# The first mean weight split in two chunks, and unread products ahead of TensorE's first real one, in a four-layer graph kernel

### What is the reference?

```python
def _L0_gnn_ref(x, adj, W):
    deg = jnp.sum(adj, axis=-1, keepdims=True)
    agg = jnp.einsum('bij,bjf->bif', adj, x) / jnp.maximum(deg, EPS)
    cat = jnp.concatenate([x, agg], axis=2)
    out = jnp.einsum('bnf,of->bno', cat, W)
    return jax.nn.relu(out)
...
x = _layernorm(x + _L0_gnn_ref(x, adj, L0_gnn_W), axis=-1)
x = _layernorm(x + _L1_gnn_ref(x, adj, ...), axis=-1)            # attention, weights adj * exp(q k)
x = _layernorm(x + _L2_gnn_ref(x, nodemask, adj, adj, ...), axis=-1)  # 8 heads, mixed with adj
x = _layernorm(x + _L3_gnn_ref(x, adj, ...), axis=-1)            # three hops over the graph
```

### Which lines change?

ScalarE's high copy of the mean weight, and VectorE's low part of it, are each made in two instructions of one row chunk, with a count after each (`first_hi`, `first_lo`). TensorE's first group of products waits per chunk for `first_lo`, and no longer for the count of the whole weight and the ones columns. Ahead of it TensorE issues eleven fp32 products of the identity with itself into `bank_A`, which `pA` later starts anew; nobody reads them.

```diff
+            def warm_start(count):
+
+                pe.wait_ge(S["ident"], 3)
+                for _ in range(count):
+                    pe.matmul(bank_A[:, 0:128], ident[:], ident[:], start=True, stop=True)
...
-            def mean_weights(g):
-
+            def mean_weights(g, first=False):
                 for c in range(C):
+                    if first:
+                        pe.wait_ge(S["first_lo"], c + 1)
                     mm = product3(bank_of(f"m{g}")[:], node_part("m", c, g), part(Wm, every, c), c == 0, c == C - 1)
                 return mm
...
-            def do_mW0(n):
-                mean_weights(0).then_inc(S["mW0"], 1)
+            def do_mW0(n, first=False):
+                mean_weights(0, first).then_inc(S["mW0"], 1)
...
-            pe.wait_ge(S["weights_lo"], WEIGHT["loM"]); pe.wait_ge(S["mXlo"], 1); do_mW0(1)
-            pe.wait_ge(S["weights_lo"], WEIGHT["loM"]); do_mW1(1, edge=True); pA(); pe.wait_ge(S["mAlo"], 1); do_mA0(1)
...
+            warm_start(11); pe.wait_ge(S["mXlo"], 1); do_mW0(1, first=True); do_mW1(1, edge=True); pA(); pe.wait_ge(S["mAlo"], 1)
...
             def hiM():
                 act.wait_ge(S["in_m"], 16 * LOADS["m"])
-                copy(Wm[0][:], wm_in)
+                for c in range(C):
+                    copy(Wm[0][:, c], wm_in[:, c]).then_inc(S["first_hi"], 1)
                 act.wait_ge(S["ident"], 3)
                 copy(my[0][:, :, D:D + 2], ones[:].rearrange("p (g n) -> p g n", g=G)).then_inc(S["weights_hi"], 1)
...
             def loM():
-                low(Wm, wm_in, every, "hiM")
+                for c in range(C):
+                    dve.wait_ge(S["first_hi"], c + 1)
+                    dve.tensor_tensor(Wm[1][:, c], wm_in[:, c], as_f32(Wm[0][:, c]), ALU.subtract).then_inc(S["first_lo"], 1)
                 low(my, ones[:].rearrange("p (g n) -> p g n", g=G), (every, every, slice(D, D + 2)), "hiM").then_inc(S["weights_lo"], 1)
```

More of the change, by code:

```diff
@@ L43 @@
 INNER_DONE = """mDeg mRdeg mSum mBn mRv aDen aRec aRden aBn aRsv gRow gM2 hR00 hR01 hR10 hR11 hBn hRsv kSc kDen kSum kBn kRsv kRsr""".split()
-SETUP = "ident in_m in_p in_q in_a in_h in_k weights_mm weights_ev weights_hi weights_lo weights_pool gate edge_pe edge_act edge_dve edge_pool".split()
+SETUP = "ident in_m in_p in_q in_a in_h in_k weights_mm weights_ev weights_hi weights_lo weights_pool first_hi first_lo gate edge_pe edge_act edge_dve edge_pool".split()
 EDGE = {
@@ L563, in do_mA0, with do_mW1 @@
                 mark(product3(bank_of("m0")[:, 0:D + 2], part(adjm, every, 0), part(my, every, 0), skip=True), edge)
-            def do_mW1(n, edge=False):
+            def do_mW1(n, edge=False, first=False):
                 pe.wait_ge(S["mXlo"], n)
-                mark(mean_weights(1), edge)
+                mark(mean_weights(1, first), edge)
             def do_mA1(n):
@@ L704, in do_kT @@
                 mm.then_inc(S["kT"], 1)
-            pe.wait_ge(S["weights_lo"], WEIGHT["loM"]); pe.wait_ge(S["mXlo"], 1); do_mW0(1)
-            pe.wait_ge(S["weights_lo"], WEIGHT["loM"]); do_mW1(1, edge=True); pA(); pe.wait_ge(S["mAlo"], 1); do_mA0(1)
-            pe.wait_ge(S["mL1"], 1); do_mA1(1); pCol(); pRow(); pe.wait_ge(S["mH1"], 1); pe.wait_ge(S["mXlo"], 2); do_mW0(2)
-            pe.wait_ge(S["ident"], 3); pe.wait_ge(S["edge_dve"], EDGE["mN", 1]); do_aXT(1); do_mW1(2, edge=True)
+            warm_start(11); pe.wait_ge(S["mXlo"], 1); do_mW0(1, first=True); do_mW1(1, edge=True); pA(); pe.wait_ge(S["mAlo"], 1)
+            do_mA0(1); pe.wait_ge(S["mL1"], 1); do_mA1(1); pCol(); pRow(); pe.wait_ge(S["mH1"], 1); pe.wait_ge(S["mXlo"], 2)
+            do_mW0(2); pe.wait_ge(S["ident"], 3); pe.wait_ge(S["edge_dve"], EDGE["mN", 1]); do_aXT(1); do_mW1(2, edge=True)
             pe.wait_ge(S["weights_lo"], WEIGHT["loP"]); do_aG(1, edge=True); pe.wait_ge(S["mL1"], 2); pe.wait_ge(S["mAlo"], 2)
```

### Where does the old version spend its time?

One profiled execution on the slowest core, in us unless ns is written; L12 is line 12 of the kernel. 1 busy time (PEld: TensorE's weight loads), 2 busy tenths in 40 slices (PEclk: granted clock), 3 DMA queues, 4 the chain that ended last, 5 costly groups with the idle time before them and its releaser, 6 DMA issues.

```text
span 1110.2 us, 27466 instructions
## 1 busy us (share of the span) xinstructions
PE 1078.9 (97%) x8832; PEld 997.1 (90%) x8832; DVE 945.5 (85%) x3791; ACT 763.9 (69%) x2383; POOL 469.0 (42%) x755
## 2 busy tenths in 40 slices
PE   6899999999999999999999999999999999999994
PEld 5799999999999999999999999999999999999983
DVE  4789988988888988888988888988888888988874
ACT  4567777766767767767777677777677677677672
POOL 4654344445443345444344434344533444343311
PEclk9899999999999999999999999999999999999999
DMA  6210121111111111111111111111111110100001
GB/s 231 88 46 27 40 59 38 48 48 34 34 43 34 48 48 34 34 43 34 48 48 34 34 43 34 48 48 34 37 40 35 47 48 0 37 26 27 15 16 34
DMA packets 53685, 48.59 MB, mean 44 GB/s; under 512 B 13328, under 2 KB 49040, under 8 KB 53648
## 3 DMA queue, kind: packets, MB, share of 16 engines
q1 hardware_dynamic: 53648, 48.14, 14.3%
HBM read 39.73 MB, written 8.39 MB: 43 GB/s over the span
## 4 chain that ended last, share of the span: by engine, by line
PE 92%; DVE 3%; DMA 2%; ACT 1%; SPq 1%; issue 1%; POOL 0%; ACTq 0%; DVEq 0%; POOLq 0%
PE bank L428 23%; PE bank L430 22%; PE bank L429 22%; PE bank L515 6%; PE bank L531 5%; PE bank L522 5%; PE bank L483 4%; PE bank L592 2%; PE bank L697 1%; DMA bout_bc<-in_L_gnn_b_out 1%; PE bank L703 1%; DMA x<-in_x 1%; SPq L180 1%; PE bank L476 0%; DMA x0T<-in_x_T 0%
## 5 line engine op out<-in xcount | busy, mean ns | idle before, releaser
L803 ACT ACTIVATE work<-bank 128x512 f32<-128x512 f32 x256 | 149.7, 600 | 68.9 <-PE bank L522 46.1
L428 PE MATMUL bank<-xT_h_hi,Wqkv_hi 128*128 128x256 f32 x512 | 146.8, 287 | 0.0
L429 PE MATMUL bank<-xT_h_lo,Wqkv_hi 128*128 128x256 f32 x512 | 144.2, 282 | 0.0
L430 PE MATMUL bank<-xT_h_hi,Wqkv_lo 128*128 128x256 f32 x512 | 143.8, 281 | 0.0
L359 POOL TENSOR_TENSOR x2b<-x,bout_bc 128x512 f32<-128x512 f32 x32 | 41.6, 1300 | 222.6 <-DVE h_h L1305 222.5
L429 PEld LDWEIGHTS bank<-xT_h_lo,Wqkv_hi 128*128 128x128 f32 x512 | 96.5, 188 | 0.0
L428 PEld LDWEIGHTS bank<-xT_h_hi,Wqkv_hi 128*128 128x128 f32 x512 | 96.5, 188 | 0.0
L430 PEld LDWEIGHTS bank<-xT_h_hi,Wqkv_lo 128*128 128x128 f32 x512 | 96.3, 188 | 0.0
L428 PE MATMUL bank<-Wy_hi,xT_k_hi 128*128 128x258 f32 (+1 forms) x256 | 92.2, 360 | 2.4 <-DVE xT_k_lo L1326 1.4
L429 PE MATMUL bank<-Wy_lo,xT_k_hi 128*128 128x258 f32 (+1 forms) x256 | 87.0, 340 | 0.0
L430 PE MATMUL bank<-Wy_hi,xT_k_lo 128*128 128x258 f32 (+1 forms) x256 | 87.0, 340 | 0.0
(11 more groups left out here) (215 smaller groups left out, 3974.5 us busy)
## 6 DMA issues: line engine op xcount, KB each, us to landing
x0T<-in_x_T SPq DMA_DIRECT2D x32, 256.0 KB, 2.6
x<-in_x SPq DMA_DIRECT2D x32, 256.0 KB, 2.7
adj<-in_adj_rows SPq DMA_DIRECT2D x64, 128.0 KB, 2.1
out<-y SPq DMA_DIRECT2D x32, 256.0 KB, 2.3
adj0T<-in_adj_T SPq DMA_DIRECT2D x32, 128.0 KB, 2.0
adj1T<-in_adj_T SPq DMA_DIRECT2D x32, 128.0 KB, 2.0
work<-in_L_gnn_W_qkv SPq DMA_DIRECT2D x1, 1536.0 KB, 9.0
mrow<-in_nodemask SPq DMA_DIRECT2D x32, 32.0 KB, 2.5
```

Source lines behind the costliest of these rows:

```text
L428: pe.matmul(o, lhs[0], rhs[0], start=first, stop=False, skip_group_check=skip)
L429: pe.matmul(o, lhs[0], rhs[1], start=False, stop=False, skip_group_check=skip)
L430: return pe.matmul(o, lhs[1], rhs[0], start=False, stop=last, skip_group_check=skip)
L803: return act.activation(dst, src, ACT.Copy)
```

### What were the times without the change?

| | |
|---|---|
| time, median of 3 runs | 1112.26 us (1111.48 to 1112.88) |
| the profiled execution | 1111.95 us, its span 1110.2 us |
| TensorE matmul busy | 1078.9 us, 97% |
| VectorE, ScalarE, GpSimd busy | 85%, 69%, 42% |
| chain that ended last | TensorE 92%, VectorE 3%, DMA 2%, ScalarE 1% |

### Did it help?

Run time stayed within half a per cent, up by 0.18%.

The changed kernel took 1115.03 us (median of 11, 1112.65 to 1116.01); the kernel before took 1112.1 us in the same comparison (median of 11, 1111.24 to 1113.61). The ratio is 1.0018 with a 95% interval of 1.001 to 1.0026: slower by about 2.0 us (0.0018 x 1112). That is within 0.2%, the likeliest of the three outcomes forecast, and the time lies in the predicted range of 1110.6 to 1115.4 us.

The account below looks back on a forecast made before the run. Bound over most of its time by TensorE, on 92% of the chain that ended last. Direct saving nil, clock loss 1.5 less 0.3: 1112.3 + 1.2 = 1113.5 us, 8 times in 10 between 1110.6 and 1115.4 us.

Parts of the forecast that it names:

- the three outcomes forecast: Whole kernel: faster by over 0.2% (chance 0.16), within 0.2% (0.62), slower by over 0.2% (0.22).
- the early gain is worth nothing: Opening: mean products done near 9.5 us, not 12.07; attention products still wait for a load; direct saving nil.
- the hole makes the clock fall: After the opening's longer idle: the granted clock falls, so attention products at 13.06 us take about 1.5 us more.
- 0.3 us of slack ahead of the copy of A: Copy of A at 20.00 us: its products ended about 0.3 us before; 1.5 less 0.3 leaves 1.2 us.
- The step from there to the end, through the load of x: After the copy of A: 1.2 us goes on through the next adjacency's copy to the loads that follow.
- the clock's: Attention products at 13.06 us: lower clock costs about 1.5 us, less 0.3, leaving 1.2 us on the chain.
- The strongest way to the other side: Slow stretch from 38 us spared, about 2.8 us, early hole free: 1109.5 us; faster by over 0.2% had chance 0.16.

### Why was the prediction right in sign and range, and which of its steps failed?

The main cause of the measured outcome, 1115.03 us against 1112.1 us (ratio 1.0018, 1.001 to 1.0026), is the eleven identity products, and their cost comes with a lower granted clock of TensorE. The identity products alone, ahead of the old kernel, made it slower (1.001, 1.0002 to 1.0019); the split of the mean weight alone did not (0.9994, 0.9986 to 1.0003). With the second pair's x loaded earlier in every kernel (x early), so that this load hides less, the ratio to the kernel before was 1.0007 (0.9998 to 1.0015) for the whole change, 0.9982 (0.9974 to 0.9991) without the change, and 0.9982 (0.9973 to 0.9991) for the change with 13 unread products in the hole between the first mean products and the attention products behind them. Executions with a mean granted clock of 0.994 or less were 8 of 12, 0 of 12 and 1 of 11 of these, and such executions are mostly the long ones: when the changed kernel was measured again, its four took 1114.52 to 1117.66 us and the other seven 1111.73 to 1113.92 us. That it is the hole which lowers the clock is not shown: with the split alone, where that hole was 1.03 us (0.99 us in the kernel before), and with the hole filled and x early (0.35 us left), the traces have the clock at its low level from 18 us all the same.

- The step that the early gain is worth nothing was right. The first mean products were done at about 9.5 us, as the prediction had it, and the attention products behind them started at 12.96 us, for 13.06 us before, because they wait for a load that nothing in the change brings forward. A hole of 3.41 us stood in place of one of 0.99 us.
- The step that the hole makes the clock fall had the fall right, but not its place, and its reason is not shown. The prediction put the low clock on the attention products, which would take 1.5 us more. In the first trace of the changed kernel they took 1.97 us, as before; the clock fell at about 18 us, to 0.56 and 0.59 of full speed in the two stretches from 18 to 22 us, after TensorE had been issuing products of one or two columns, and the small weight products took 2.05 us for 1.11 us. In a second trace of the same kernel the clock was low from 12.7 to 16.1 us, so that the attention products took 0.88 us more, and again from 19.5 to 22.9 us. The Trainium skill, in "TensorE: Matmul & The Clock Gate", section "What's actually happening", says that what sets the clock runs freely and does not start anew with the kernel. By that the place can differ from execution to execution, and these two traces agree.
- The step of 0.3 us of slack ahead of the copy of A, so that 1.2 us reach the loads behind it, had about the right size where it was traced, though the delay came from the small weight products: the second adjacency's low part started at 22.02 us for 21.08 us, 0.94 us later.
- The step from there to the end, through the load of x, failed as the prediction put it. In the first trace those 0.94 us vanished, because the load of x, issued 0.96 us later (26.75 for 25.79 us), landed in 5.43 us for 6.38 us; the first result was stored at 150.26 us in both. And with x loaded earlier, so that this link is gone, 2.5 us were still between the two kernels. The other way to the end is TensorE's own: from 13 to 26 us its weight products, the second pair's mean products and its transposes follow one another on the chain, and what a low clock adds there reaches the end in part. Against a trace without a low stretch, one of 3.4 us from 18 us moved the first store by 0.40 us, one of 6.8 us by 2.07 us.
- So the term that was mis-sized is the clock's: 1.5 us in one place, less 0.3, against about 2.0 us by the ratio, with both the length and the place of the low stretches changing between executions. The forecast of 1113.5 us was 1.5 us short of the median. That it came so near is in part luck, since the place where it put the loss and the way by which it sent it to the end were not those of the traces.
- The strongest way to the other side, that the change would spare TensorE the low stretch from 38 us and win 2.8 us, came about in its first half and won nothing. The first trace of the changed kernel has the full clock there, 1.00 for 0.51, and the second pair's attention sum starts at 57.02 us for 57.00 us: at the full clock the chain there runs through VectorE and GpSimd from 39 to 51 us instead of through TensorE, and arrives no earlier.

What stays open: why the identity products make executions with a low mean clock more frequent, and by what the unread products in the hole make them rarer. The executions of the change that were traced, of 1112.65, 1111.73 and (x early) 1110.54 us, were each the shortest of their group. That the long ones lose their time in longer or repeated low stretches is inferred from their mean clock and from two long executions of other kernels, both with the hole filled and x early (1113.73 and 1113.38 us, mean clock 0.993); each of these had 6.8 us at the low level from 18 us and 3.4 us more near 1086 us. It was not seen in the change itself. With the x load left in its place, filling the hole gave 1112.76 us, an interval (0.9996 to 1.0013) that overlaps that of the change in the same comparison (1.0002 to 1.0024); the clear separation is the one with x early.

### What carries over to other kernels?

Eleven products issued only to raise the clock did not pay here: the work that they made faster ran into a load that lands when it lands, so that idle time moved from in front of that work to behind it, and executions with a low mean clock became more frequent (27 of 46, against 14 of 122 without them). Look first at what TensorE would wait for next; bringing that load forward was not tried here, and putting unread products into the wait gave the loss back with x early, for a reason that stays open. And where an engine's clock falls in other places from execution to execution, one trace shows a case and not the rule: compare the mean clock of all executions.

### What was not expected of the hardware?

The clock fell well behind the hole, at about 18 us after one that ended at 12.96 us, with TensorE busy by the profile all the time between. All nine traces with the split, the identity products or both have a low stretch that begins near there (18.0 to 19.5 us in eight of them, 21.8 us in the one whose fill ran late), whether TensorE had stood idle ahead of the attention products for 3.41 us or for 0.34 us; the two traces without either have none between the end of the first mean products and 38 us. The stretches lasted 3.4 us in seven of the nine, and 6.8 us in two, both with the hole filled. One more of 3.4 us, at 1085 to 1089 us, stood in the trace of the kernel before with x early (busy time by stretch):

```profile
1085.00:1087.00 2.00, 2.00 (x7) 1.52 (x7) 1.70 (x7) 0.00 (x0) 0.34 (x3) 0.61 0.00 0
1087.00:1089.00 2.00, 2.00 (x7) 1.51 (x6) 0.55 (x2) 0.00 (x0) 1.22 (x3) 0.54 0.00 0
```

From the store at 1062.35 us to that at 1093.48 us it took 31.13 us there, against 29.83 us in the change with x early (1062.25 to 1092.08 us), whose clock stayed at 1.00 between 1085 and 1089 us: 1.3 us. On the chain there are eleven unread products that the kernel before itself issues ahead of the last transposes; they took 4.37 us on it, where the same eleven were done in 2.79 us at the full clock. That execution took 1111.95 us, 1.2 us above its kernel's median. The two long executions with the hole filled had such a stretch in the same place, at 1086 to 1091 us, and the same 31.1 us between those two stores.
